# Scores of the second tile behind the first up product of the FFN, in a graph transformer layer

**Profile.** The page is one execution under the profiler, slowest core; times in us unless marked ns, Lnnn a source line. Parts: engine busy times, 40 slices in busy tenths (PEclk is TensorE's granted clock), DMA queues, the critical chain, the costliest instruction groups (busy, mean ns, idle before and its releaser), DMA issues. The chain is left out here.

```text
span 2355.6 us, 60628 instructions
## 1 busy us (share of the span) xinstructions
PE 2255.4 (96%) x20928; PEld 2119.0 (90%) x20928; DVE 1553.3 (66%) x3458; ACT 1138.9 (48%) x2748; POOL 637.5 (27%) x868
## 2 busy tenths in 40 slices
PE   5999999999999999999999996699999999999995
PEld 4999999999999999999999996689888988888894
DVE  5656656656656656666666654477777777777774
ACT  4555555555555555555555553234333433333342
POOL 0212212212212212212212211144434444443443
PEclk8999999999999999999999998799999999999997
DMA  5011111111111111111111102222322322232221
GB/s 182 26 33 31 35 32 31 35 32 31 35 32 31 35 32 31 35 32 31 35 32 31 35 26 74 70 69 83 90 76 75 94 77 75 79 93 76 75 85 55
DMA packets 118085, 127.84 MB, mean 54 GB/s; under 512 B 36128, under 2 KB 114336, under 8 KB 117792
## 3 DMA queue, kind: packets, MB, share of 16 engines
q1 hardware_dynamic: 118048, 127.36, 18.6%
HBM read 70.43 MB, written 25.17 MB: 41 GB/s over the span
## 5 line engine op out<-in xcount | busy, mean ns | idle before, releaser
L1120 PE MATMUL g_banks<-g_w_hi,g_hT_hi 128*128 128x384 f32 x1152 | 405.7, 352 | 11.9 <-issue 11.9
L743 DVE SCALAR_TENSOR_TENSOR gate<-tanh,half 128x256 f32<-128x256 f32 x384 | 163.2, 425 | 368.4 <-ACT tanh L578 365.3
L1120 PE MATMUL g_banks<-g_w_lo,g_hT_hi 128*128 128x384 f32 x1152 | 391.5, 340 | 0.0
L1120 PE MATMUL g_banks<-g_w_hi,g_hT_lo 128*128 128x384 f32 x1152 | 391.1, 340 | 0.0
L335 PE MATMUL hidden<-x1T_hi,w_hi 128*128 128x256 f32 x1152 | 345.1, 300 | 2.1 <-DVE x1T_lo L735 2.1
L576 ACT ACTIVATE half<-hidden,col 128x256 f32<-128x256 f32 x384 | 182.1, 474 | 316.7 <-PE hidden L335 316.6
L335 PE MATMUL hidden<-x1T_hi,w_lo 128*128 128x256 f32 x1152 | 323.7, 281 | 0.0
L335 PE MATMUL hidden<-x1T_lo,w_hi 128*128 128x256 f32 x1152 | 322.5, 280 | 0.0
L841 POOL TENSOR_SCALAR power<-power 128x2 f32<-128x2 f32 x64 | 14.1, 220 | 1067.2 <-ACT squares L564 1067.2
L468 PE MATMUL y<-w_hi,h_lo 128*128 128x384 f32 x768 | 259.2, 338 | 0.0
L468 PE MATMUL y<-w_hi,h_hi 128*128 128x384 f32 x768 | 258.9, 337 | 0.0
(11 more groups left out here) (143 smaller groups left out, 5224.8 us busy)
## 6 DMA issues: line engine op xcount, KB each, us to landing
g_acc<-g_itself SPq DMA_DIRECT2D x256, 96.0 KB, 2.1
xT_in<-in_xT SPq DMA_DIRECT2D x32, 384.0 KB, 3.1
x_in<-in_x SPq DMA_DIRECT2D x32, 384.0 KB, 3.0
mid<-normed SPq DMA_DIRECT2D x32, 384.0 KB, 2.5
g_m_in<-mid SPq DMA_DIRECT2D x32, 384.0 KB, 3.3
g_m_res<-mid SPq DMA_DIRECT2D x32, 384.0 KB, 3.8
out<-g_result SPq DMA_DIRECT2D x32, 384.0 KB, 2.5
scratch<-scratch SPq DMA_DIRECT2D x128, 50.0 KB, 1.9
```

What stands on the lines that cost most here:

```text
L743: dve.scalar_tensor_tensor(out=gate[:, c % 2, :], in0=tanh[:, c % 2, :], scalar=1.0, in1=half[:, c % 2, :], op0=ALU.add, op1=ALU.mult).the ...
L1120: mm = pe.matmul(banks[:, 3 + n % 3, 0:D], x[:, k, t * P:(t + 1) * P], w[:, r + k, :], start=(q == 0), stop=(q == len(terms) - 1))
```

**Starting point.**

| | us |
|---|---|
| median of 3 runs | 2355.22 (2354.67 to 2356.86) |
| profiled execution, its own time | 2357.37 |
| span of the profile | 2355.6 |
| TensorE matmul busy | 2255.4 (96%) |
| VectorE busy | 1553.3 (66%) |
| ScalarE busy | 1138.9 (48%) |
| GpSimd busy | 637.5 (27%) |

**Reference program.**

```python
q, k, v = split_heads(x @ wq + bq), split_heads(x @ wk + bk), split_heads(x @ wv + bv)   # 8 heads of 48
scores = jnp.einsum('bhqd,bhkd->bhqk', q, k) * scaling + attn_bias[:, None, :, :]
attn = jax.nn.softmax(scores, axis=-1)
ctx = jnp.einsum('bhij,bhjd->bhid', attn, v).transpose(0, 2, 1, 3).reshape(b, n, d)
x = _rmsnorm(x + ctx @ wo + bo, alpha1, gamma1)
ff = jax.nn.silu(x @ w1 + b1) @ w2 + b2                                                  # 384 -> 1536 -> 384
x = _rmsnorm(x + ff, alpha2, gamma2)
```

**Change tried.** TensorE issues the scores of the second tile behind the up product of chunk 0, where they stood directly behind the scores of the first tile. In the step that has no FFN part, the first one, the order stays as it was. The lists of the other engines are unchanged.

```diff
@@ -481,13 +481,14 @@
                 if a is not None:
                     values(a, 1)
                     scores(a, 0)
-                    scores(a, 1)
                 for c in range(FC):
                     if f is not None:
                         hidden_chunk(f, c)
                         if c >= LAG:
                             down(f, c - LAG, a)
                     if a is not None:
+                        if c == 0:
+                            scores(a, 1)
                         if c == 3:
                             transpose_probs(a, f, 0)
                         if c == 4:
```

**Outcome.** The edit hardly moved the run time (+0.31%).

| | before | after |
|---|---|---|
| median, us | 2355.17 (2354.67 to 2356.86, 8 runs) | 2362.8 (2361.79 to 2363.82, 8 runs) |
| ratio | | 1.0031, 95% interval 1.0021 to 1.0041 |
| span of the profile, us | 2355.6 | 2361.9 |
| TensorE matmul busy, us | 2255.4 | 2264.1 |
| VectorE busy, us | 1553.3 | 1552.0 |

The account below looks back on a forecast made before the run. The prediction took TensorE to bound the kernel where the change acts; the down product starting some 0.55 us later, saved wait included, in 31 steps gives 17 us: 2355 + 17 = 2372 us, range 2361 to 2379 us.

Parts of the forecast that it names:

- that TensorE bounds the kernel there, and pays for each wait: Where the change acts: TensorE waits only tenths of a microsecond a step, so any stall is paid in full.
- that the saved wait would not be kept: Second scores' 0.18 us wait for the values' copy is filled by the up product, but TensorE waits later and longer.
- the 3.77 us from the second bias addition to the end of the low part: VectorE's chain ahead of the first down product, 993.16 to 996.93 before, moved on unchanged to end near 997.64.
- The way to the other side that the forecast named, a shorter chain: VectorE's chain some 0.5 us shorter, only the saved wait left: about 2350 us; chance of over 0.2% faster 0.06.
- the start of the second bias addition: On VectorE, from 993.16 before to near 993.87, after the later second scores.
- the 0.24 us between the end of the first scores and the first bias addition: VectorE's start after the first scores (991.60 to 991.84), added to the second scores' end to place the second addition.
- the modelled end of its scores: Second scores end when scores and up product are through: 993.81 less the saved 0.18, at 993.63.
- 0.29 slack: Before the change, TensorE takes up the down product at 997.22, 0.29 us after the low part's end.
- 0.1 to restart: TensorE needs about 0.1 us from the low part's end to the down product, estimated from a 0.15 us gap.
- some 0.55 and 17: First down product some 0.55 us later in each of 31 steps, 17 us in all.

Follow-up runs that it names:

- all four kernels with the new order: Changed kernel (2362.8 us) and its three variants: shift behind the low part (2356.1), gate 0 early (2373.4), scores after the second up product (2395.0).
- gate 0 early: Changed kernel with VectorE's gate 0 moved ahead of the second bias addition: 2373.43 us, ratio 1.0075 to the kernel before.

**Why the forecast was right in its way and wrong in its size.**

**The main cause.** The kernel became 7.6 us slower (0.31%) because the first down product of each step now waits on VectorE for the low part of hidden chunk 0. VectorE has the second tile's bias addition ahead of it in its list, and that needs the second scores, which TensorE now computes one up product later. The low part ends 0.32 us later in the step (8.91 against 8.59 us), 0.28 us of slack is used up, the down product starts 0.14 us later and, once started from a wait, its block takes 0.08 us more (1.13 against 1.05): 0.22 us in each of 31 steps. Seen from TensorE, 0.35 us instead of 0.12 pass from the last matmul ahead of the down product to its first, a wait of 0.23 us. Shown by the run that kept TensorE's new order and only moved another of VectorE's instructions, the shift of the second tile (the subtraction of the peak), behind the low part: 2356.1 us, level with the kernel before, and by the run with the second scores one up product later still: the low part 1.06 us later, the step 1.06 us longer, 2395.0 us.

**Right: that TensorE bounds the kernel there, and pays for each wait.** TensorE recovered nothing in the rest of the step: a difference of 0.22 us stands unchanged from the first transposes of the probabilities to the next step.

**Right: that the saved wait would not be kept; by luck, how much of it there was.** The second scores had waited 0.18 us for the copy of the values. The forecast let the up product of chunk 1 start 0.18 us earlier, and it does, but two terms that the forecast did not have cancel there. The block behind the first scores starts 0.26 us sooner after them (1.12 to 0.86 us), and the up product of chunk 0 hands over to scores 0.09 us later than it had to another up product (0.21 against 0.12 us from its last matmul). A third term follows: the up product of chunk 1 now stands behind scores, and its second matmul comes 0.22 us after its first instead of 0.12. So the extra change between scores and products costs about 0.2 us of the 0.26, and TensorE comes to the last matmul ahead of the down product only 0.09 us earlier than before. This was lost in the wait: 0.23 + 0.08 - 0.09 = 0.22 us a step. With the shift moved, 0.03 us of the wait and the 0.08 us of the slower block remained, and the step was 0.02 us longer than before. Without them the new order would be worth some 0.09 us a step, 3 us in all; this is an estimate from these distances, and no run had the wait entirely gone.

**Wrong: the 3.77 us from the second bias addition to the end of the low part.** The forecast took them for VectorE's work, which would move as a block. They came to 3.49 us. This is the step that failed: in the kernel before the chain held waits for ScalarE's tanhs that no idle time in the trace gives away. Timeline of the kernel before (L698 is the peak, L702 the shift, L578 tanh, L743 the gate):

```profile
994.36 0.68 DVE L698 TENSOR_REDUCE peak<-scratch 128x8 f32<-128x512 f32 x1
...
994.46 0.47 ACT L578 ACTIVATE tanh<-hidden,col 128x256 f32<-128x256 f32 x1
...
995.12 0.42 DVE L743 SCALAR_TENSOR_TENSOR gate<-tanh,half 128x256 f32<-128x256 f32 x1
...
995.47 0.68 DVE L702 TENSOR_TENSOR scratch<-scratch,peak 128x512 f32<-128x512 f32 x1
...
995.51 0.47 ACT L578 ACTIVATE tanh<-hidden,col 128x256 f32<-128x256 f32 x1
...
996.17 0.42 DVE L743 SCALAR_TENSOR_TENSOR gate<-tanh,half 128x256 f32<-128x256 f32 x1
```

Gate 0 started 0.19 us after the recorded end of its tanh (6.59 to 6.78 us in the step), and gate 1 likewise (7.64 to 7.83), each when VectorE had just become free: 0.76 and 0.71 us behind the instruction ahead of them, where 0.60 is usual. After the change TensorE computes the up product of chunk 0 1.13 us earlier, so its tanh ends at 5.46, about when the second bias addition starts. Gate 1 comes later than its tanh asks as well, and both distances shrink to 0.60. That is 0.17 and 0.10 us, 0.27 of the missing 0.28. The same move of the shift, made in the kernel before, left the time at 2355.7 us and shows the wait openly: gate 1 stayed at 7.83 and VectorE stood idle for 0.62 us until the tanh came. The way to the other side that the forecast named, a shorter chain, was therefore real, with 0.28 us and not the 0.5 us that it would have taken to lose the wait.

**Wrong: the start of the second bias addition.** It came 0.60 us later, where the forecast had 0.71. It had taken the 0.24 us between the end of the first scores and the first bias addition for the lag from TensorE to VectorE. The second one started 0.07 us after the modelled end of its scores (997.26 + 0.93 = 998.19, then 998.26), so the lag was taken 0.17 us too long; in part this was made good because the scores ended 0.07 us later than the forecast, which took the start of the next product for their end. The first addition stands right behind the copy of the values, which had ended 0.20 us before it; why it took these 0.20 us stays open.

**The sum.** Forecast: 0.71 later, 0.29 slack, 0.1 to restart. This makes 0.52 us a step, 16 us; the forecast said some 0.55 and 17. Measured: 0.60 later, 0.28 off the chain, 0.28 slack, 0.10 from the low part's end to the restart, 0.08 for the slower block, which the forecast did not have: 0.60 - 0.28 - 0.28 + 0.10 + 0.08 = 0.22 us a step, 7 us. The 2362.8 us lie near the lower end of the forecast range of 2361 to 2379. Since most of a delay was to be taken up by slack, an error of 0.39 us in the delay (0.28 in the chain, 0.11 in its start) more than halved the result. The restart, 0.1 us, had been estimated rightly.

**VectorE's fixed order.** The Trainium skill, Perfetto Trace Analysis, in the section "Tensor Engine Instruction (MATMUL, LD_WEIGHTS)", calls ScalarE, VectorE and GpSimd strict FIFO. The trace of the changed kernel agrees: with a tanh ready at 5.46 us the gate of chunk 0 started at 7.23, behind the second tile's work.

**What to carry to other kernels.**

Moving a block back on the engine that bounds the kernel moves it back also for the engine that reads it, and everything that stands behind its reader in that engine's list is late as well; follow that list to the next result that the first engine needs, and compare the delay with the slack there. Before moving a chain of instructions as a rigid block, look at the distances between starts: one that is longer than its neighbours (here 0.76 and 0.71 against 0.60 us) may hold a wait for another engine, which a shift can dissolve. Where slack eats most of a delay, an error of a few tenths of a microsecond decides the size, and the range should start at the case in which each doubtful tenth is dropped.

**What was not expected of the hardware.**

- A wait that ends about when the engine gets free costs time, though the trace shows no idle time. Gates 0 and 1 start 0.19 us after their tanh's recorded end in each case where the tanh binds them (6.59 to 6.78 and 7.64 to 7.83 in the kernel before, 5.46 to 5.65 with gate 0 early); the gate of chunk 2 in the kernel before starts 0.03 us after its own (9.19 to 9.22). Why the first two need more stays open.
- VectorE's bias additions, peaks and shifts are recorded as 0.68 us long and start 0.60 us apart where the wait has long been met, so the rows overlap by 0.08 us. With a peak directly ahead of the shift that reads it, the distance is 0.71 us (1006.96 to 1007.67 with gate 0 early), and from a bias addition to the peak that reads it 0.72 us (996.32 to 997.04 in the changed kernel).
- The releaser that a trace names can be the wrong one. The same wait ahead of the down product was put down to "issue" (0.25 and 0.43 us) and to the rounding on ScalarE (1.34 us), while in all four kernels with the new order it ended 0.10 us after VectorE's low part.
- After a wait the first matmul of the down product starts 0.25 us ahead of the second (1001.85 to 1002.10), where 0.17 us is the distance otherwise: the wait costs TensorE some 0.08 us more than it lasts. An up product starts as slowly behind scores with no wait reported: 0.22 to 0.23 us from its first matmul to its second (996.01 to 996.24 in the changed kernel) against 0.12 us.
